# Attention projections in a single-core kernel: one fp32 product in place of three products of fp32r parts

### What is the reference?

```python
def _attention(x, wq, wk, wv, wo):          # x: 8 x 512 x 256, 16 heads of 16, 4 key/value heads
    q = (x @ wq).reshape(B, S, N_HEADS, HEAD_DIM).transpose(0, 2, 1, 3)
    k = (x @ wk).reshape(B, S, N_KV_HEADS, HEAD_DIM).transpose(0, 2, 1, 3)
    v = (x @ wv).reshape(B, S, N_KV_HEADS, HEAD_DIM).transpose(0, 2, 1, 3)
    q = q * cos + _rotate_half(q) * sin
    k = k * cos + _rotate_half(k) * sin
    scores = where(causal, einsum(q, k) / sqrt(HEAD_DIM), -inf)
    out = einsum(softmax(scores), v)
    return out.transpose(0, 2, 1, 3).reshape(B, S, D) @ wo
...
x = x + _attention(_rmsnorm(x, g1), wq, wk, wv, wo)
x = x + _moe(_rmsnorm(x, g2), gate, w1, w2, w3)
```

### Which lines change?

The weights, the transposed normed input and the transposed attention output are kept as plain fp32, once each. Each `mm3` of the four projections becomes one fp32 matmul. ScalarE's copy of a transposed bank now releases TensorE by itself; the subtractions on VectorE are gone, those of the weights too, and the output weights are loaded where they are used.

```diff
-        wA = [sb(f"wA{i}", [P, KT, WQ + WK + WV], F32R) for i in range(2)]
-        wO = [sb(f"wO{i}", [P, KT, D], F32R) for i in range(2)]
+        wA = sb("wA", [P, KT, WQ + WK + WV])
+        wO = sb("wO", [P, KT, D])
...
-                        w = [wA[i][:, k, c:c + P] for i in range(2)]
-                        last = mm3(nc, bank, w[0], w[1], xrT[0][:, k, :], xrT[1][:, k, :], k == 0, k == KT - 1)
+                        last = nc.tensor.matmul(bank, wA[:, k, c:c + P], xrT[:, k, :], start=(k == 0), stop=(k == KT - 1))
...
-                                last = mm3(nc, bank[:, j * WV:(j + 1) * WV], l[0], l[1], w[0], w[1],
-                                           kt == 0, kt == KT - 1)
+                                last = nc.tensor.matmul(bank[:, j * WV:(j + 1) * WV], xrT[:, kt, j * P:(j + 1) * P],
+                                                        wA[:, kt, WQ + WK:], start=(kt == 0), stop=(kt == KT - 1))
...
-                            last = mm3(nc, ps[:, TAILB, k * D:(k + 1) * D], l[0], l[1],
-                                       wO[0][:, kt, :], wO[1][:, kt, :], kt == 0, kt == KT - 1)
+                            last = nc.tensor.matmul(ps[:, TAILB, k * D:(k + 1) * D], o2T[:, kt, j * P:(j + 1) * P],
+                                                    wO[:, kt, :], start=(kt == 0), stop=(kt == KT - 1))
...
-                    nc.scalar.copy(xrT[0][:, n, :], front_bank(e, n)).then_inc(front_hi, 1)
+                    nc.scalar.copy(xrT[:, n, :], front_bank(e, n)).then_inc(front_evac, 1)
...
-                    nc.scalar.copy(o2T[0][:, n, :], ps[:, TAILB, :]).then_inc(tail_hi, 1)
+                    nc.scalar.copy(o2T[:, n, :], ps[:, TAILB, :]).then_inc(tail_evac, 1)
...
-                    if n < KT:
-                        dve.wait_ge(front_hi, KT * f + n + 1)
-                        nc.vector.tensor_tensor(xrT[1][:, n, :], bank, xrT[0][:, n, :].bitcast(F32),
-                                                ALU.subtract).then_inc(front_evac, 1)
...
-                    if n < KT:
-                        dve.wait_ge(tail_hi, KT * t + n + 1)
-                        nc.vector.tensor_tensor(o2T[1][:, n, :], ps[:, TAILB, :], o2T[0][:, n, :].bitcast(F32),
-                                                ALU.subtract).then_inc(tail_evac, 1)
...
-            dve_prep.link(dve, nc.vector.tensor_copy(wO[0][:], on2[:, 0:KT, :]))
-
-            for kt in range(KT):
...
-                    nc.vector.tensor_tensor(lo[:, kt, at:at + n], src, h32[:, at:at + n], ALU.subtract)
...
-            nc.vector.tensor_tensor(wO[1][:], on2[:, 0:KT, :], wO[0][:].bitcast(F32), ALU.subtract).then_inc(weights_ready, 1)
+                last = nc.vector.tensor_copy(wA[:, kt, WQ + WK:], raw[:, kt, D + WV:D + 2 * WV])
+            last.then_inc(weights_ready, 1)
...
-            sp.dma_start(on2[:, 0:KT, :], wo.rearrange("(k p) n -> p k n", p=P)).then_inc(weights_loaded, 16)
+            sp.dma_start(wO[:], wo.rearrange("(k p) n -> p k n", p=P)).then_inc(weights_loaded, 16)
```

More of the change, by code:

```diff
@@ L118, in softmax_attention @@
         xr = sb("xr", [P, NJ, D])
-        xrT = [sb(f"xrT{i}", [P, KT, S], F32R) for i in range(2)]
+        xrT = sb("xrT", [P, KT, S])
         rc = sb("rc", [P, 3, S])
@@ L135, in softmax_attention @@
         on2 = sb("on2", [P, NJ, D])
-        o2T = [sb(f"o2T{i}", [P, KT, S], F32R) for i in range(2)]
+        o2T = sb("o2T", [P, KT, S])
         y2 = sb("y2", [P, NJ, D])
@@ L146, in softmax_attention @@
         pool_prep = Steps(sem("pool_prep_step"), 2)
-        dve_prep = Steps(sem("dve_prep_step"), 2)
+        dve_prep = Steps(sem("dve_prep_step"), 1)
         weights_ready = sem("weights_ready")
@@ L157, in softmax_attention @@
         front_evac = sem("front_evac")
-        front_hi = sem("front_hi")
         parts_ready = sem("parts_ready")
@@ L177, in softmax_attention @@
         tail_psum = sem("tail_psum")
-        tail_hi = sem("tail_hi")
         tail_evac = sem("tail_evac")
@@ L342, in pe_part @@
                             for kt in range(KT):
-                                l = [xrT[i][:, kt, j * P:(j + 1) * P] for i in range(2)]
-                                w = [wA[i][:, kt, WQ + WK:] for i in range(2)]
-                                last = mm3(nc, bank[:, j * WV:(j + 1) * WV], l[0], l[1], w[0], w[1],
-                                           kt == 0, kt == KT - 1)
+                                last = nc.tensor.matmul(bank[:, j * WV:(j + 1) * WV], xrT[:, kt, j * P:(j + 1) * P],
+                                                        wA[:, kt, WQ + WK:], start=(kt == 0), stop=(kt == KT - 1))
                     if k:
@@ L432, in pe_part @@
                         for kt in range(KT):
-                            l = [o2T[h][:, kt, j * P:(j + 1) * P] for h in range(2)]
-                            last = mm3(nc, ps[:, TAILB, k * D:(k + 1) * D], l[0], l[1],
-                                       wO[0][:, kt, :], wO[1][:, kt, :], kt == 0, kt == KT - 1)
+                            last = nc.tensor.matmul(ps[:, TAILB, k * D:(k + 1) * D], o2T[:, kt, j * P:(j + 1) * P],
+                                                    wO[:, kt, :], start=(kt == 0), stop=(kt == KT - 1))
                     if k:
@@ L510, in dve_part @@
                         prepare_weights(dve)
-                elif what == "front" and k:
-                    if n < KT:
-                        dve.wait_ge(front_hi, KT * f + n + 1)
-                        nc.vector.tensor_tensor(xrT[1][:, n, :], bank, xrT[0][:, n, :].bitcast(F32),
-                                                ALU.subtract).then_inc(front_evac, 1)
-                    elif n < 8:
+                elif what == "front" and k and n >= KT:
+                    if n < 8:
                         T, rot = T_ORDER[(n - 2) // 2], n % 2
@@ L556, in dve_part @@
                                             ALU.mult).then_inc(ot_evac, 1)
-                elif what == "tail" and k:
-                    if n < KT:
-                        dve.wait_ge(tail_hi, KT * t + n + 1)
-                        nc.vector.tensor_tensor(o2T[1][:, n, :], ps[:, TAILB, :], o2T[0][:, n, :].bitcast(F32),
-                                                ALU.subtract).then_inc(tail_evac, 1)
[L562 to L568, removed]
+                elif what == "tail" and k and n >= KT:
+                    dve.wait_ge(tail_psum, NT * t + n + 1)
+                    if n == KT and not first(t):
+                        dve.wait_ge(y2_stored, 16 * t)
+                    j = 2 * (n - KT)
+                    nc.vector.tensor_copy(y2[:, j:j + 2, :],
+                                          ps[:, TAILB, :].rearrange("p (j d) -> p j d", j=2)).then_inc(tail_evac, 1)
         def zero_stacks(i):
@@ L585, in prepare_weights @@
             dve_prep.link(dve, ins)
[L586 to L590, removed]
             for kt in range(KT):
@@ L595, in prepare_weights @@
                 kv = raw[:, kt, D:D + WV].rearrange("p (h c) -> p h c", c=HD)
-                nc.vector.tensor_copy(hi[:, kt, 0:D], raw[:, kt, 0:D])
-                nc.vector.tensor_copy(hi[:, kt, WQ + WK:], raw[:, kt, D + WV:D + 2 * WV])
+                nc.vector.tensor_copy(wA[:, kt, 0:D], raw[:, kt, 0:D])
                 for src, at, n in ((qv, D, D), (kv, WQ + P, WV), (kv, WQ + P + WV, WV)):
-                    dst = hi[:, kt, at:at + n].rearrange("p (h c) -> p h c", c=HD)
+                    dst = wA[:, kt, at:at + n].rearrange("p (h c) -> p h c", c=HD)
                     nc.vector.tensor_scalar(dst[:, :, 0:8], src[:, :, 8:16], -1.0, None, ALU.mult)
@@ L602, in prepare_weights @@
                 for at in (WQ, WQ + WV):
-                    nc.vector.tensor_copy(hi[:, kt, at:at + WV], raw[:, kt, D:D + WV])
-            dve_prep.link(dve, nc.vector.tensor_copy(wO[0][:], on2[:, 0:KT, :]))
-            for kt in range(KT):
[L607 to L611, removed]
-                    nc.vector.tensor_tensor(lo[:, kt, at:at + n], src, h32[:, at:at + n], ALU.subtract)
[L613 to L618, removed]
-            nc.vector.tensor_tensor(wO[1][:], on2[:, 0:KT, :], wO[0][:].bitcast(F32), ALU.subtract).then_inc(weights_ready, 1)
+                    nc.vector.tensor_copy(wA[:, kt, at:at + WV], raw[:, kt, D:D + WV])
+                last = nc.vector.tensor_copy(wA[:, kt, WQ + WK:], raw[:, kt, D + WV:D + 2 * WV])
+            last.then_inc(weights_ready, 1)
         def pool_part(pool, f, m, e, t, par):
```

### Where does the old version spend its time?

The page is one execution under the profiler, slowest core; times in us unless marked ns, Lnnn a source line. Parts: engine busy times, 40 slices in busy tenths (PEclk is TensorE's granted clock), DMA queues, the critical chain, the costliest instruction groups (busy, mean ns, idle before and its releaser), DMA issues. The chain is left out here.

```text
span 1672.1 us, 28018 instructions
## 1 busy us (share of the span) xinstructions
PE 1510.0 (90%) x10280; PEld 1206.2 (72%) x10280; DVE 894.5 (53%) x2146; ACT 594.7 (36%) x1244; POOL 499.0 (30%) x375
## 2 busy tenths in 40 slices
PE   1589999999999689999999999965799999999997
PEld 1466666666765467878878778855688888888886
DVE  7486776776763256555465365585233333333332
ACT  0014444444546324342343242220334333334333
POOL 4332213213200044352343342221133333333332
PEclk9679999999999989999999999987899999999999
DMA  2553254245240334344244342012952222222221
GB/s 70 108 109 81 56 96 103 55 87 114 54 77 15 104 115 136 117 131 132 86 144 116 103 123 53 5 26 65 316 157 38 39 39 39 38 35 38 39 39 26
DMA packets 96243, 138.84 MB, mean 83 GB/s; under 512 B 10880, under 2 KB 61824, under 8 KB 96112
## 3 DMA queue, kind: packets, MB, share of 16 engines
q1 hardware_dynamic: 76720, 106.89, 24.1%
q0 software_dynamic: 19392, 30.16, 9.9%
HBM read 79.18 MB, written 57.28 MB: 82 GB/s over the span
## 5 line engine op out<-in xcount | busy, mean ns | idle before, releaser
L1903 PE MATMUL ps<-W,xT 128*128 x1206 | 318.1, 399 | 7.8 <-DMA W<-w_scratch 7.8
L459 ACT ACTIVATE prob<-ps 128x512 f32<-128x512 f32 x320 | 188.0, 600 | 209.7 <-PE ps L392 205.2
L1903 PEld LDWEIGHTS ps<-W,xT 128*128 128x128 f32 x1206 | 213.7, 190 | 43.3 <-issue 8.7
L1999 DVE TENSOR_TENSOR h<-sl,ps 128x256 f32<-128x256 f32 x201 | 84.7, 421 | 283.1 <-ACT sl L1969 283.1
L1878 POOL DMA_INDIRECT out<-yo,qs x67 | 106.3, 1587 | 307.4 <-ACT yo L1981 287.3
L360 PE MATMUL ps<-kp,qs 128*128 128x512 f32 (+3 forms) x512 | 171.3, 387 | 23.5 <-DMA kp<-qk_scratch 15.3
L540 DVE CUSTOM_DVE_ANT_0 ps<-ps,causal 128x512 f32<-128x512 f32 (+1 forms) x256 | 157.4, 637 | 52.2 <-PE ps L360 50.9
L1969 ACT ACTIVATE sl<-ps 128x256 f32<-128x256 f32 x201 | 77.0, 383 | 249.0 <-PE ps L1903 249.0
L360 PEld LDWEIGHTS ps<-kp,qs 128*128 128x128 f32 x512 | 95.3, 203 | 81.1 <-issue 43.8
L386 PE MATMUL ps<-qs,kp 128*128 128x512 f32 (+3 forms) x512 | 137.5, 334 | 1.4 <-DMA qs<-negT 1.4
L78 PE MATMUL ps<-W,hT 128*128 x402 | 129.6, 322 | 0.1
(11 more groups left out here) (262 smaller groups left out, 3475.7 us busy)
## 6 DMA issues: line engine op xcount, KB each, us to landing
W<-w_scratch SPq DMA_DIRECT2D x72, 256.0 KB, 5.8
qk_scratch<-qk SPq DMA_DIRECT2D x24, 512.0 KB, 2.8
qs<-qk_scratch SPq DMA_DIRECT2D x96, 128.0 KB
rt<-in_L_ffn_w SPq DMA_DIRECT2D x24, 384.0 KB, 4.6
w_scratch<-whi SPq DMA_DIRECT2D x24, 384.0 KB, 2.8
w_scratch<-wlo SPq DMA_DIRECT2D x24, 384.0 KB, 2.8
kp<-qk_scratch SPq DMA_DIRECT2D x96, 64.0 KB
x_sb<-in_L_attn_x POOLq DMA_DIRECT2D x8, 512.0 KB, 6.5
```

The source lines that it names most:

```text
L459: nc.scalar.activation(o, w, ACT.Exp, scale=HD ** -0.5).then_inc(exp_done, 1)
L1903: last = nc.tensor.matmul(ps[:, HB + s % 3, :], l, r, start=(n == 0), stop=(n == 5))
L1999: nc.vector.tensor_tensor(h32[s % 2], sl[s % 2], ps[:, HB + s % 3, 256:512], ALU.mult).then_inc(h_ready, 1)
```

### How long did it take before?

| | before |
|---|---|
| median of 3 runs | 1678.56 us |
| the profiled execution, its span | 1673.94 us, 1672.1 us |
| busy in the span | PE 90%, PEld 72%, DVE 53%, ACT 36%, POOL 30% |
| 250 to 450 us (inside the pipeline) | PE 192.0 of 200 us, DVE 140.1, ACT 91.1, POOL 48.7; granted clock 1.00 |
| 60 to 150 us (first passes) | PE 75.8 of 90 us, DVE 68.6; granted clock 0.79 |
| PE idle at line 78 until line 560 (DVE) had ended, 60 to 535 us | 3.0 us in 6 waits |

### Did it help?

The edit hardly moved the run time (-0.42%).

The changed kernel takes 1670.65 us (median of 15 runs, 1664.97 to 1674.75) against 1678.56 us before (15 runs). The ratio is 0.9958, interval 0.9945 to 0.9971: faster by 0.42%, about 7 us (7.9 us between the medians). The forecast was 1681 us, slower than before.

The account below looks back on a forecast made before the run. The prediction took TensorE to bound the kernel. Queries and keys +17 us (2 hidden), output projection +6, values -6, earlier start -5 and vanished waits -7 made about +3 us, hence 1681 us, range 1668 to 1694.

Parts of the forecast that it names:

- the earlier start: At the kernel's start, without the weights' remainders, the first projection begins near 30.5 us instead of 35.99: -5 us.
- The price of a product: In the projections, one fp32 matmul of 512 columns takes 0.88 us, against 0.70 us for three fp32r matmuls.
- queries and keys: Their projections over 8 sequences: 96 matmuls at +0.18 us, +17 us, of which 2 us hide behind GpSimd.
- output projection: The projection of the attention output over 8 sequences: 64 matmuls at +0.10 us, +6 us.
- values: The values' projection over 8 sequences: 64 matmuls at -0.10 us, -6 us.
- its own rows: Profile rows cited for matmul costs: fp32r starts 0.23 to 0.24 us apart at 512 columns, fp32 four times for both records.
- the fp32 row that it used: The kernel's only full-width fp32 product, of 128 columns: 32 records in 3.84 us, 0.12 us a record, two per matmul.
- The failing step: Where the change acts, TensorE's own time decides; work taken from VectorE counts only where TensorE waits for it.
- the relief: TensorE's waits for the attention output's remainder, 5.5 and 3.0 us, nearly vanish with a few smaller ones: -7 us.
- The sum: All terms over the whole kernel together: about +3 us, of which TensorE's existing pauses may hide a little.
- The other side: Longer matmuls fill first-pass pauses, so the clock rises sooner, and VectorE delays row maxima less: 1664 us.

Follow-up runs that it names:

- the experiment: The changed kernel with three fp32r products of the rounded parts for each fp32 product, no remainders: 1655.15 us, ratio to before 0.9869.
- the second series of the changed kernel: The changed kernel run again without further change: median 1669.59 us of 7 runs, ratio to before 0.9956.
- the three experiments: The changed kernel with three fp32r products without remainders (1655.15 us), with awaited subtractions put back (1683.89 us), or with weights' remainders put back (1672.70 us).

### Why was the prediction wrong?

The change gains about 7 us (0.42%). Its longer fp32 products cost about as much as the absent subtractions on VectorE give back, and what is left over, as far as it was located, is the earlier start; part of the gain also goes with a higher granted clock, whose cause stays open. With the awaited subtractions put back the kernel took 1683.89 us in place of 1670.65, so their absence is worth 13 us; with three fp32r products in place of each fp32 product, still without remainders, it took 1655.15 us, so the longer products cost 15 us. At the end of the softmax attention both are 13 to 14 us (570.4 and 543.1 us, against 556.6 as the mean of two traces). The measured time lies in the stated range of 1668 to 1694 us, but the kernel became faster where the forecast was slower.

- **The price of a product** was right. The prediction put an fp32 product of 512 columns at 0.88 us against 0.70 for three fp32r products; between equal neighbours the trace shows 0.17 us more. Its terms for queries and keys (+17, of which 2 hidden), output projection (+6) and values (-6) make +15 us; the experiment shows 13.5 us at the end of the softmax attention and 14 to 15 in the medians. In part that is luck: its own rows, four times the 0.23 to 0.24 us of an fp32r matmul, give 0.92 to 0.96 us, which would have made the sum 4 to 8 us higher, and the fp32 row that it used, 0.12 us for a record of 128 columns, hardly differs from the 0.11 us between fp32r matmuls of 64 columns, so it could not tell a price per column from a least distance. The Trainium skill, "FP8 and Floating Point Precision", section "TensorE Precision Notes", says that true FP32 takes four passes through the array. The trace is near that rule: at full clock a product of 512 columns takes about 0.86 us (two records, 0.43 us apart), 3.7 times the 0.23 us of one fp32r matmul.
- **The earlier start** was about right: predicted 5 us, and the first projection begins 5.3 us earlier. The transposes of the first sequence's row maxima come 4.0 and 4.7 us earlier (99.08 and 98.61 us in the two traces after, 103.12 and 103.32 before), and at 103.34 us with the weights' remainders put back. That cost 4 to 6 us at the end of the softmax attention, and 2 to 3 us in the medians.
- **The failing step** was "TensorE's own time decides, and work taken from VectorE counts only where TensorE waits for it", with the relief priced at 7 us from 8.5 us of TensorE's listed waits for the remainders. It is worth 13 to 14 us. TensorE was busy 192 of 200 us, but for 13.9 us at the beginning of each sequence VectorE works without a pause, and what lies there delays the next thing that TensorE needs from it, whichever that is. Four subtractions that nothing waited for still lengthened each sequence by 0.95 us: TensorE then waited 0.75 us for the normed input, for which it does not wait in the steady sequences of any other traced kernel. So the list of waits for the remainder, 1.15 us a sequence, could not show the price, 1.51 us; where the other 0.36 us arise was not located. The Trainium skill, "Perfetto Trace Analysis", section "Identifying the Most-Contended Engine", says that the busy share of matmuls does not measure well how near TensorE is to its limit, and looks at the busy share of the weight loads, among others. By that share TensorE stood lower here: between 250 and 450 us its weight loads were busy 66% of the time and VectorE 70%, where the prediction went by the matmuls' 96%.
- **The sum** changed sign by that step: with 13.8 us for the relief in place of 7, the forecast of +3 us becomes -4. At the end of the softmax attention the single effects give 13.5 - 13.8 - 5.2 = -5.5 us, and the two pairs of traces show -4.3 (560.9 us before, 556.6 after, each the mean of two). By the medians the sum does not close: against the second series of the changed kernel, which ran beside the three experiments, the single effects give 14.4 - 14.3 - 3.1 = -3.0 us, and the change measured -8.4 (1669.59 against 1677.98). Why it does not was not located. The clock has a part in the gain: its mean over the runs is 0.960 before (24 runs) and 0.964 and 0.967 in the two series of the changed kernel. Over those 24 runs 0.01 more of clock goes with 9 us less, which makes an estimated 4 to 6 us. The three kernels that each take one part of the change back have 0.964 to 0.966, so no single part explains the higher clock; and as they have it too, it hardly closes the sum. The programs behind the softmax attention, whose code is the same in all the kernels, take 1109.8 to 1114.8 us in eight traces, before and after alike.
- **The other side**, as the prediction named it, was that VectorE delays the row maxima less and that longer matmuls make the clock rise sooner. The maxima do come earlier, but TensorE's listed waits for them did not shrink (8.0 and 8.4 us in the two traces before, 8.5 and 9.0 in the two after, from 60 to 535 us); the relief showed elsewhere. The clock is higher, but longer matmuls are not needed for it: with three fp32r products it is 0.964 too. In the first passes, 60 to 150 us, it is 0.79 and 0.80 in the two traces before, 0.80 and 0.84 in the two after, which does not decide.

The steady step is an accident worth noting: 61.15 us before, 61.16 us after, with 1.5 to 1.7 us moved on each side. The step closes from either side: without the subtractions it falls from 61.15 to 59.49 us with fp32r products and from 62.67 to 61.16 with fp32 products. An unchanged step was no sign that nothing had changed.

### What carries over to other kernels?

Look for the pacer in each stretch of a pipeline's step, not in its average: work in a stretch in which an engine has no idle time can cost, though nothing waits for it and another engine is 96% busy over the step. A list of waits names the result that an engine waited for; with another operation in the other engine's list, the wait can take another name (here the normed input, 0.75 us a sequence). To price work on such an engine, add an operation of the same length that nothing waits for, and compare the step of the pipeline, which repeats to 0.04 us here, rather than the time of the kernel, which varies by 5 to 14 us from run to run; then count the passes in which the step grows. A change whose parts pull both ways can leave the step where it was, so each part is measured alone.

### What did the runs show of the hardware?

- An fp32 matmul of 512 columns costs 0.17 us more than three fp32r matmuls; of 64 columns it costs less: 16 records in 1.9 us for 8 matmuls (0.24 us each), against 0.33 us for three fp32r matmuls, whose starts lie 0.11 us apart at 64 columns and 0.23 to 0.24 us at 512: twice as far for eight times the columns.
- The time of one kernel goes with its granted clock from run to run: 0.01 more of mean clock goes with 9 us less in 24 runs of the kernel before and 10 us less in 15 of the changed one. In the second trace of the changed kernel, against the first, the programs behind the softmax attention were 3.3 us shorter (1111.5 against 1114.8 us), and the mean clock was 0.965 against 0.960.
